# One 256-column product per chunk for the centred rows and their gamma multiple, with copies in column halves

### What does this kernel compute?

```python
h = jnp.maximum(_layernorm(x, axis=-1), 0.0)
u = par_u[0] * par_u[1] * (diag_u[:, None] * h[:2048] @ W_u) + h[:2048]
i = par_i[0] * par_i[1] * (diag_i[:, None] * h[2048:] @ W_i) + h[2048:]
e = jnp.concatenate([u, i], axis=0)
y = adj @ (adj.T @ e)
mu = jnp.mean(y, axis=-1, keepdims=True)
var = jnp.var(y, axis=-1, keepdims=True)
out = x + (y - mu) * jax.lax.rsqrt(var + 1e-5) * ln_gamma + ln_beta + h
```

### Which lines change?

The two constant matrices stand side by side in one tile, and each product of a chunk takes both as 256 moving columns. Its result lies in two neighbouring banks per chunk, and the banks of the chunks are assigned anew. The separate gamma product and its semaphore are gone. Each of the four copies is cut into two of 256 columns, the first covering chunks 0 and 1, the second chunks 2 and 3, each half with a semaphore of its own; TensorE waits for a half before the chunks in it.

```diff
-        center = sb("center", [P, P])
-        center_gamma = sb("center_gamma", [P, P])
+        center_both = sb("center_both", [P, 2, P])
+        center, center_gamma = center_both[:, 0, :], center_both[:, 1, :]
...
-        y_banks = {LAST: (t_ps[:, 0, :], t_ps[:, 1, :]), 0: (acc[:, 0, :], acc[:, 1, :]), 1: (acc[:, 2, :], acc[:, 3, :]),
-                   2: (acc[:, LAST, :], turn1[:, :]), 3: (t_ps[:, 0, :], t_ps[:, 1, :])}
+        banks = ctx.enter_context(nc.psum_tensor("banks", [P, 8, 512], FP32))
+        acc = banks[:, 0:CHUNKS, :]
+        t_ps = banks[:, CHUNKS:CHUNKS + 2, :]
+        turn1 = banks[:, CHUNKS + 2, :]
+        y_bank = {LAST: CHUNKS, 0: CHUNKS - 1, 1: CHUNKS + 1, 2: 0, 3: 2}
...
+        def y_parts(c, part):
+            return banks[:, y_bank[c]:y_bank[c] + 2, :].rearrange("p b (r g n) -> p (b r) g n", g=2, n=P)[:, :, part, :]
...
-                def copy_quadrant(a):
-                    dst = yT[:, 0:ROWS4, :].rearrange("p g (r a i) -> p (g r) a i", a=QUADRANTS, i=Q)
-                    s.copy(dst[:, :, a, :], acc[:, a, :].rearrange("p (r i) -> p r i", i=Q)).then_inc(yT_copied, 1)
+                def copy_quadrant(a, half):
+                    act.wait_ge(rows4_final, 2 * QUADRANTS)
+                    dst = yT[:, 2 * half:2 * half + 2, :].rearrange("p g (r a i) -> p (g r) a i", a=QUADRANTS, i=Q)
+                    s.copy(dst[:, :, a, :], acc[:, a, half * W:(half + 1) * W].rearrange("p (r i) -> p r i", i=Q))\
+                        .then_inc(yT_copied[half], 1)
...
-                copy_yT(1)
-                copy_yT(2)
+                for half in range(2):
+                    copy_quadrant(0, half)
+                    copy_quadrant(1, half)
...
-                    s.activation(sq1[:, ORDER[n], :], y_banks[ORDER[n]][0], ACT.Square).then_inc(squared1, 1)
+                    s.activation(sq1[:, ORDER[n], :].rearrange("p (r n) -> p r n", n=P), y_parts(ORDER[n], 0), ACT.Square).then_inc(squared1, 1)
...
-                    dve.wait_ge(y_times_gamma, n + 1)
...
-                    ins = v.tensor_tensor(by_half(y_sb, c), by_pair(y_banks[c][1]), rstd, ALU.mult)
-                    ins.then_inc(y_scaled, 1)
+                    v.tensor_tensor(by_half(y_sb, c), y_parts(c, 1).rearrange("p r (h d) -> p r h d", h=2), rstd, ALU.mult)\
+                        .then_inc(y_scaled, 1)
...
-                copy_quadrant(2)
-                copy_quadrant(3)
+                for half in range(2):
+                    copy_quadrant(2, half)
+                    copy_quadrant(3, half)
...
+                    both = center_both[:, :, :].rearrange("p g n -> p (g n)")
                     for r in range(HALF):
-                        ins = t.matmul(y_banks[c][0][:, r * P:(r + 1) * P], yT[:, c, r * P:(r + 1) * P], center[:, :],
-                                       start=True, stop=True)
+                        ins = t.matmul(banks[:, y_bank[c] + r // 2, (r % 2) * 2 * P:(r % 2 + 1) * 2 * P],
+                                       yT[:, c, r * P:(r + 1) * P], both, start=True, stop=True)
                     ins.then_inc(y_centered, 1)
-
-                def gamma_y(n):
-                    c = ORDER[n]
-                    for r in range(HALF):
-                        ins = t.matmul(y_banks[c][1][:, r * P:(r + 1) * P], yT[:, c, r * P:(r + 1) * P],
-                                       center_gamma[:, :], start=True, stop=True)
-                    ins.then_inc(y_times_gamma, 1)
...
-                pe.wait_ge(yT_copied, QUADRANTS)
-                for n in range(1, CHUNKS + 1):
-                    if n < CHUNKS:
-                        if n == CHUNKS - 1:
-
-                            pe.wait_ge(y_scaled, 1)
+
+                pe.wait_ge(y_scaled, 1)
+                for half in range(2):
+                    pe.wait_ge(yT_copied[half], QUADRANTS)
+                    for n in range(1 + 2 * half, 3 + 2 * half):
                         center_y(n)
-                    if n > 1:
-                        gamma_y(n - 1)
```

More of the change, by code:

```diff
@@ L121, in gnn_kernel @@
         assert at_ <= CHUNKS * CHUNK * W
-        acc = ctx.enter_context(nc.psum_tensor("acc", [P, CHUNKS, 512], FP32))
-        t_ps = ctx.enter_context(nc.psum_tensor("t_ps", [P, 2, 512], FP32))
-        turn1 = ctx.enter_context(nc.psum_tensor("turn1", [P, 512], FP32))
-        y_banks = {LAST: (t_ps[:, 0, :], t_ps[:, 1, :]), 0: (acc[:, 0, :], acc[:, 1, :]), 1: (acc[:, 2, :], acc[:, 3, :]),
-                   2: (acc[:, LAST, :], turn1[:, :]), 3: (t_ps[:, 0, :], t_ps[:, 1, :])}
+        banks = ctx.enter_context(nc.psum_tensor("banks", [P, 8, 512], FP32))
[3 more added lines that the diff above has]
+        y_bank = {LAST: CHUNKS, 0: CHUNKS - 1, 1: CHUNKS + 1, 2: 0, 3: 2}
         turn = [turn1, t_ps[:, 1, :]]
@@ L181, in gnn_kernel @@
         last_final = sem("last_final")
-        yT_copied = sem("yT_copied")
+        yT_copied = [sem(f"yT_copied{half}") for half in range(2)]
         yT_last_copied = sem("yT_last_copied")
@@ L187, in gnn_kernel @@
         std1_made = sem("std1_made")
-        y_times_gamma = sem("y_times_gamma")
         y_scaled = sem("y_scaled")
@@ L432, in _, with copy_last @@
                         strip(i, b)
-                def copy_yT(n):
-                    c = ORDER[n]
[L436 to L443, removed]
-                def copy_quadrant(a):
-                    dst = yT[:, 0:ROWS4, :].rearrange("p g (r a i) -> p (g r) a i", a=QUADRANTS, i=Q)
-                    s.copy(dst[:, :, a, :], acc[:, a, :].rearrange("p (r i) -> p r i", i=Q)).then_inc(yT_copied, 1)
+                def copy_last():
+                    act.wait_ge(last_final, 2)
+                    s.copy(yT[:, LAST, :], acc[:, LAST, :]).then_inc(yT_last_copied, 1)
+                def copy_quadrant(a, half):
[3 more added lines that the diff above has]
+                        .then_inc(yT_copied[half], 1)
                 def square_y(n):
                     act.wait_ge(y_centered, n + 1)
-                    s.activation(sq1[:, ORDER[n], :], y_banks[ORDER[n]][0], ACT.Square).then_inc(squared1, 1)
+                    s.activation(sq1[:, ORDER[n], :].rearrange("p (r n) -> p r n", n=P), y_parts(ORDER[n], 0), ACT.Square).then_inc(squared1, 1)
                 def root_y(n):
@@ L457, in root_y @@
                                  bias=eps_sb[:, 0:1]).then_inc(std1_made, 1)
-                copy_yT(0)
+                copy_last()
                 square_y(0)
                 root_y(0)
-                copy_yT(1)
-                copy_yT(2)
+                for half in range(2):
+                    copy_quadrant(0, half)
+                    copy_quadrant(1, half)
                 for n in range(1, CHUNKS + 1):
@@ L579, in _, with copy_quadrant @@
                         strip(i, b)
-                def copy_quadrant(a):
+                def copy_quadrant(a, half):
                     dve.wait_ge(rows4_final, 2 * QUADRANTS)
-                    dst = yT[:, 0:ROWS4, :].rearrange("p g (r a i) -> p (g r) a i", a=QUADRANTS, i=Q)
-                    v.tensor_copy(dst[:, :, a, :], acc[:, a, :].rearrange("p (r i) -> p r i", i=Q))\
-                        .then_inc(yT_copied, 1)
+                    dst = yT[:, 2 * half:2 * half + 2, :].rearrange("p g (r a i) -> p (g r) a i", a=QUADRANTS, i=Q)
+                    v.tensor_copy(dst[:, :, a, :], acc[:, a, half * W:(half + 1) * W].rearrange("p (r i) -> p r i", i=Q))\
+                        .then_inc(yT_copied[half], 1)
                 def var_y(n):
@@ L757, in finish_last @@
                     center_y(0)
-                    gamma_y(0)
                 pe.wait_ge(t_made, STRIPS)
```

### Where does the old version spend its time?

One profiled execution on the slowest core, in us unless ns is written; L12 is line 12 of the kernel. 1 busy time (PEld: TensorE's weight loads), 2 busy tenths in 40 slices (PEclk: granted clock), 3 DMA queues, 4 the chain that ended last, 5 costly groups with the idle time before them and its releaser, 6 DMA issues.

```text
span 387.7 us, 10754 instructions
## 1 busy us (share of the span) xinstructions
PE 376.2 (97%) x4510; PEld 202.1 (52%) x4510; DVE 274.8 (71%) x267; ACT 210.3 (54%) x415; POOL 154.0 (40%) x160
## 2 busy tenths in 40 slices
PE   6899999999999999999999999999999999999984
PEld 5764555554546354554546354555545364545354
DVE  5997664998757676877667687768777576877136
ACT  4833674767654828374563829274563729283032
POOL 3894632623624615516234160606233350615013
PEclk9999999999999999999999999999999999999999
DMA  7999999999999999999899989989898989000002
GB/s 229 352 348 348 350 349 350 350 350 348 349 349 348 348 348 348 348 315 326 282 315 296 314 293 310 299 257 328 277 319 290 313 295 319 20 0 2 2 29 108
DMA packets 106071, 107.78 MB, mean 278 GB/s; under 512 B 2377, under 2 KB 104777, under 8 KB 106057
## 3 DMA queue, kind: packets, MB, share of 16 engines
q1 hardware_dynamic: 105760, 107.55, 87.1%
q10 hardware_dynamic: 296, 0.02, 0.1%
HBM read 106.25 MB, written 1.31 MB: 277 GB/s over the span
## 4 chain that ended last, share of the span: by engine, by line
PE 94%; DVE 2%; ACT 1%; DMA 1%; issue 1%; ACTq 0%; POOL 0%; POOLq 0%
PE t_ps L665 44%; PE acc L683 37%; PE acc L695 9%; DMA at<-in_L_gnn_diag_i_dram 1%; PE acc L655 1%; PE acc L744 1%; ACT tT_q L408 1%; PE t_ps L744 1%; PE acc L751 0%; DVE a_in L584 0%; DVE at L489 0%; DVE a_in L599 0%; DVE a_in L604 0%; ACT at_last L414 0%; PE t_ps L751 0%
## 5 line engine op out<-in xcount | busy, mean ns | idle before, releaser
L531 DVE STREAM_TRANSPOSE at<-a_in 128x1024 f32<-128x1024 f32 x160 | 184.3, 1209 | 44.8 <-issue 23.2
L280 POOL TENSOR_TENSOR moved<-a_in,zero_sb 32x512 f32<-32x512 f32 x114 | 117.5, 1030 | 187.0 <-DMA a_in<-in_adj_dram 179.9
L665 PE MATMUL t_ps<-a_in,e_sb 128*64 128x256 f32 x1600 | 177.0, 380 | 0.0
L665 PEld LDWEIGHTS t_ps<-a_in,e_sb 128*64 128x64 f32 x1600 | 113.2, 137 | 69.5 <-issue 14.5
L683 PE MATMUL acc<-at,t_rep 32*64 32x512 f32 x2560 | 142.7, 590 | 0.3 <-DVE t_rep L551 0.3
L396 ACT COPY moved<-a_in 32x512 f32<-32x512 f32 x190 | 116.9, 615 | 20.9 <-DMA a_in<-in_adj_dram 16.5
L683 PEld LDWEIGHTS acc<-at,t_rep 32*64 32x64 f32 x2560 | 54.6, 132 | 85.9 <-issue 85.0
L408 ACT COPY tT_q<-tT_sb 32x256 f32<-32x256 f32 x160 | 64.5, 403 | 19.6 <-DVE tT_sb L544 16.2
L401 ACT COPY tT_hi<-t_ps 64x256 f32<-64x256 f32 x20 | 7.4, 368 | 105.9 <-PE t_ps L665 105.8
L536 DVE STREAM_TRANSPOSE at_last<-moved 128x2048 f32<-128x2048 f32 x19 | 43.0, 2263 | 3.5 <-POOL moved L280 3.5
L544 DVE TENSOR_TENSOR tT_sb<-t_ps,tT_hi 64x512 f32<-64x512 f32 x20 | 13.6, 679 | 36.5 <-ACT tT_hi L401 36.5
(11 more groups left out here) (71 smaller groups left out, 91.2 us busy)
## 6 DMA issues: line engine op xcount, KB each, us to landing
a_in<-in_adj_dram SPq DMA_DIRECT2D x100, 1024.0 KB, 8.8
resid<-in_x_dram SPq DMA_DIRECT2D x5, 256.0 KB, 4.8
out_dram<-a_in SPq DMA_DIRECT2D x5, 256.0 KB, 2.0
at<-in_L_gnn_W_u_dram SPq DMA_DIRECT2D x2, 16.0 KB, 3.6
at<-in_L_gnn_W_i_dram SPq DMA_DIRECT2D x2, 16.0 KB, 3.6
at<-in_L_gnn_par_u_dram ACTq DMA_DIRECT2D x1, 0.0 KB
at<-in_L_gnn_par_i_dram ACTq DMA_DIRECT2D x1, 0.0 KB
at<-in_L_gnn_diag_u_dram ACTq DMA_DIRECT2D x1, 8.0 KB, 4.1
```

The costliest lines, as they stand in the source:

```text
L280: gp.tensor_tensor(dst, src, zero, ALU.subtract).then_inc(last_moved[b], 1)
L531: v.transpose(dst, src).then_inc(turned[b][g], TURN // 2)
L665: ins = t.matmul(t_ps[o:o + D, b, 0:W], e_sb[:, c * CHUNK + r, :], a_in[:, slot, r, :], start=(c == 0 and r < 2), stop=(c == CHUNKS - 1 an ...
```

### What were the times without the change?

| | us |
|---|---|
| median of 3 runs | 389.66 (389.55 to 389.89) |
| the profiled execution's own time | 389.55 |
| its span | 387.7 |
| TensorE matmul busy | 376.2 (97%) |
| VectorE busy | 274.8 (71%) |
| ScalarE busy | 210.3 (54%) |
| GpSimd busy | 154.0 (40%) |

### What was expected?

The prediction took the chain after the adjacency stream, copies then TensorE without a gap then the last chunk's tail, to bound the end. Its terms, +1.5 - 0.54 = +1.0 us, gave 390.65 us, range 390.1 to 391.1.

### Faster or slower?

Change in run time: +0.41%.

| | before | after |
|---|---|---|
| median, first timing | 389.62 us (389.47 to 390.02, 7 executions) | 390.89 us (390.46 to 392.39, 7 executions) |
| ratio, first timing | | 1.0041, 95% interval 1.0028 to 1.0055 |
| median, timed again | 389.67 us (389.32 to 389.86, 11 executions) | 390.73 us (390.60 to 391.02, 7 executions) |
| ratio, timed again | | 1.0030, 95% interval 1.0019 to 1.0042 |
| profiled execution, first timing: time, span | 389.55, 387.7 us | 392.31, 390.3 us |

The changed kernel is slower by some 0.3 to 0.4%, and both intervals exclude 1. In the first timing its executions lie in two groups: 390.46, 390.56, 390.87, 390.89 and 392.22, 392.31, 392.39 us. The profile was taken of one of the second group.

What follows compares the result with a forecast made beforehand.

Steps and rivals of the forecast that it cites:

- six narrow groups of 8 passes to the worth of eight: TensorE ahead of the end of the last centring: 5.64 us before, about 7.2 us after, 1.5 us more on the path.
- A wide product costs what two narrow ones do: TensorE's product per chunk: 1.74 to 1.77 us, the sum of two narrow ones; halving the weight loads gives almost nothing.
- rival in which narrow passes are bound by their weight loads: TensorE: a wide pass costs hardly more than 0.111 us, VectorE sets the pace, end near 388.8 us; chance of faster 0.08.
- TensorE to start 0.54 us sooner: Copies ahead of the first product: with half copies TensorE starts after 0.76 us in place of 1.30, 0.54 us earlier.
- The tail: From 381.14 us to the add's end at 385.18: keeps its order and its 4.0 us, and the store behind it too.
- The change acts in the last 14 us: Place of the effect: only the end, after the adjacency stream; the sum has no term for the start.

### Why was the prediction right about the end and missed part of the first timing?

**The main cause: the gamma columns now stand ahead of the Squares.** TensorE streams as many columns at the end as before, but each chunk's Square (ScalarE's squaring of the centred rows, the head of the chain that ends the kernel) must wait for the whole 256-column product. From the first product to the last Square it took 7.18 us with the wide product and 5.66 us before. With wide products alone and whole copies the kernel took 391.26 us (389.67 before) and 12.66 us from the first copy to the end of the last add (11.05 before), 1.61 us more, 1.53 of them between first product and last Square. The prediction said that ahead of the last Square TensorE's work would grow from six narrow groups of 8 passes to the worth of eight, +1.5 us. Measured +1.52 us: right, in mechanism and size.

**A wide product costs what two narrow ones do.** The prediction put it at 1.74 to 1.77 us a chunk against 2 x 0.89. The last three Squares of the changed kernel start 1.73 us apart:

```profile
380.22 0.60 ACT L452 ACTIVATE a_in<-banks 128x512 f32<-128x512 f32 x1 [1.13 <-PE banks L747]
...
381.94 0.60 ACT L452 ACTIVATE a_in<-banks 128x512 f32<-128x512 f32 x1 [0.94 <-PE banks L747]
...
383.67 0.60 ACT L452 ACTIVATE a_in<-banks 128x512 f32<-128x512 f32 x1 [0.94 <-PE banks L747]
```

So having half as many passes, and half as many weight loads, saves 1.78 - 1.73 = 0.05 us a chunk. The Trainium skill, page "TensorE: Matmul & The Clock Gate", section "Wait — 56ns, not 53.3ns?", gives a matmul at the full clock a fixed cost of about 2.5 ns beyond its columns. The trace agrees in kind and not in size: 0.05 us saved by 8 passes instead of 16 is about 6 ns a pass; what makes up the rest isn't shown. The prediction's rival in which narrow passes are bound by their weight loads, ending near 388.8 us, is refuted by the same 1.73 us.

**Half copies give back half a microsecond.** The prediction expected TensorE to start 0.54 us sooner when it waits for copies of 256 columns and not of 512. With half copies in front of the wide products the end took 12.12 us, with whole copies 12.66: 0.54 us. Against the kernel before it was 0.45 us (0.90 us from the first copy to the first product in place of 1.35), 0.09 less than predicted, for a further 0.1 us of "issue" stands ahead of that product in every variant that has the wait for the scaled chunk just before the wait for the copies. Where that comes from wasn't tried. Half copies with the old narrow products took 389.21 us, 0.45 us less than the 389.66 beside them (ratio 0.9989, interval 0.9979 to 0.9998): this half of the change is the one that pays.

**The tail kept its length.** The prediction let the 4.04 us from the last Square to the end of the last chunk's add stand, and they are 4.04 after. It depends on VectorE: with only the last chunk's product split the last Square came 0.83 us sooner but the end just 0.30, since VectorE was still scaling the second chunk when the last sum could have started. That kernel took 390.40 us, and its end 11.82 us. With half copies and no wide product at all the end took 10.57 us. So the gamma columns of the earlier chunks are on the path as well, by 1.25 us.

**The sum, and the step that failed.** Predicted +1.0 us, to 390.65 us, with a range of 390.1 to 391.1. The end took 1.52 - 0.45 = 1.07 us more, and timed again the kernel took 390.73 us beside 389.67. But the first timing, with a median of 390.89 us, gave a ratio of 1.0041, and 389.62 x 1.0041 = 391.22 us is above the top of the range. The step that failed there is the prediction's first: "The change acts in the last 14 us". It put the start of the kernel at nothing in the sum and gave no reason. Three of seven executions took 392.2 to 392.4 us. In the one of them that was profiled TensorE's clock was at 0.50 to 0.51 of full from 12 to 15 us: 21 passes between 12 and 16 us in place of 35, which cost 1.42 us. It isn't a steady cost of the change: timed again, none of seven executions was above 391.02 us, and the profiled one had a full clock. Whether the change makes it likelier isn't shown.

**What stays open** is what makes the clock fall, and whether it fell in the other two long executions. Their mean granted clock over the whole span, 0.996 and 0.995, lies within the 0.995 to 0.998 of the changed kernel's other ones, where the profiled one has 0.992; the ends of the span move this mean too, so it decides nothing. In the profiled execution in which it fell TensorE had been idle 1.30 us ahead of it, from 6.62 us on, for a late vector of 64 numbers, and that was the suspect. But the kernel before, with fewer warm-up passes and a gap of 0.83 us there, took 389.61 us, with a full clock in the profile. In the profile of the kernel with wide products alone TensorE was idle 1.50 us, from 7.70 us on, and in that of the kernel before 1.18 us, from 8.31 us on, with a full clock too. A longer warm-up had no execution above 390.88 us in twelve, but neither had the unchanged one any above 391.02 in its second seven. No run shows that the gap is the cause, and none made a gap of 1.30 us at the same place. The later runs were made on two chips, and the record doesn't say on which one the first timing was, so a difference between chips isn't excluded either.

The pace of the very first passes moves as well. The 14 warm-up passes that start at 4.63 us took 1.99 us in the execution in which the clock fell later, 2.16 in the kernel before and 3.22 in the changed kernel timed again, where they ran at 0.22 us each. The Trainium skill, same page, section "Part 1: The HAM clock gate (the "warmup" mystery)", says that one and the same kernel has different numbers of matmuls at the lower clock from run to run. The two profiles of the changed kernel agree with it in these 14 passes. The sentence is on the warm-up; the fall at 12 us, behind passes at full pace, is not what it describes.

### What carries over to other kernels?

Before two products are joined into one, count what waits for the first of them alone: where both stream from the same weights in the same passes, the joined one takes as long as the two (1.73 against 1.78 us here), and its first consumer starts later by the second one's time (1.52 us at the last Square here). Put the result that heads the longer chain first, and let the other run while the chain works; and where the chain's next engine is nearly full, do so for all chunks and not only the last (0.30 us for the last alone, 1.55 us for all four). Cutting the copies that a first product waits for is worth doing by itself (0.48 us at the end), if the order lets the second halves run beside it.

### What did the runs show of the hardware that wasn't expected?

- The clock can fall near the start of a kernel on one core, in one execution and not in another of the same program: 0.50 to 0.51 of full for 3 us, which cost 1.42 us, in the profiled one of three long executions in fourteen. The kernel before had one in 35 at 391.03 us, 1.4 us above its median, which was not profiled.
- The first passes of a kernel can take 0.22 us in place of 0.111 while the windows view gives a granted clock of 1.00 (changed kernel timed again, 4.63 to 7.65 us). So at the start the pace of the passes has to be read beside the clock.
- The end is repeatable to the hundredth of a microsecond: 12.12 us in both profiles of the changed kernel, though their executions were 390.60 and 392.31 us long (7.18 us of it from the first product to the last Square in both). So a difference of this size is read better from a stretch of the trace than from seven total times.
- A product of float32 shows as two passes of 0.111 us for 128 columns, or as two of 0.216 us (1.73 / 8) for 256. The time goes by the columns: eight weight loads more cost at most 0.05 us a chunk.
